# TensorE takes two gate blocks and the query and key of the next batch ahead of the last sixteen additions of an iteration

## The edit

On TensorE, the wait for x2T and the blocks 0 and 1 of `gate_up`, with `project` (query and key of the batch after) behind them, move from the head of an iteration to the end of the one before, in front of `add_y(b, 14)`, `add_kept(b, 3)` and `add_y(b, 15)`; for batch 0 they stay at the head. `gate_up` 3 goes ahead of `add_y(b, 2)`, `gate_up` 5 ahead of `add_y(b, 6)`, and `turn_xl` behind `add_y(b, 3)`. On ScalarE, `gate(b, 0)`, `copy_qk(b + 1)` and `gate(b, 1)` go further ahead among the decays, and the normalisation of x for the next attention goes behind them. The amount of work is the same.

```diff
--- before.py
+++ after.py
@@ -544,16 +544,16 @@
                 more = b < B - 1
                 decay(b, 0)
                 decay(b, 1)
+                gate(b, 0)
+                if more:
+                    copy_qk(b + 1)
+                decay(b, 2)
+                gate(b, 1)
                 if more:
                     normed(xl, (b + 1) * TB, 1, xl_ready)
-                decay(b, 2)
                 if b == HB:
                     save_y()
-                gate(b, 0)
                 decay(b, 3)
-                if more:
-                    copy_qk(b + 1)
-                gate(b, 1)
                 decay(b, 4)
                 gate(b, 2)
                 decay(b, 5)
@@ -1127,28 +1127,31 @@
                                          start=(i == 0), stop=(i == NI - 1))
                 last.then_inc(down_ps, 1)
 
+            def open_feed(b):
+                pe.wait_ge(xl2T_ready, b + 1)
+                gate_up(b, 0)
+                gate_up(b, 1)
+                if b < B - 1:
+                    project(b + 1)
+
+            open_feed(0)
             for b in range(B):
                 more = b < B - 1
-                pe.wait_ge(xl2T_ready, b + 1)
-                gate_up(b, 0)
-                if more:
-                    project(b + 1)
-                gate_up(b, 1)
                 if more:
                     energy(b + 1)
+                gate_up(b, 2)
                 if b == HB:
                     pe.wait_ge(y_saved, HB)
                     start_y(1)
-                gate_up(b, 2)
+                gate_up(b, 3)
                 add_y(b, 2)
-                gate_up(b, 3)
                 add_kept(b, 0)
+                add_y(b, 3)
                 if more:
                     turn_xl(b + 1)
-                add_y(b, 3)
                 gate_up(b, 4)
+                gate_up(b, 5)
                 add_y(b, 6)
-                gate_up(b, 5)
                 add_kept(b, 1)
                 if more:
                     turn_att(b + 1)
@@ -1168,11 +1171,11 @@
                     if b:
                         pe.wait_ge(zT_ready, b)
                     turn_x2(b + 1)
+                    pe.wait_ge(x2_ready, b + 1)
+                    open_feed(b + 1)
                 add_y(b, 14)
                 add_kept(b, 3)
                 add_y(b, 15)
-
-                pe.wait_ge(x2_ready, b + 1)
 
             pe.wait_ge(zT_ready, B - 1)
             turn_z(B - 1)
@@ -1269,6 +1272,7 @@
             pe.wait_ge(ld_keys, 32)
             pe.wait_ge(ld_exp, 32)
             pe.wait_ge(sz_ready, 2)
+            pe.wait_ge(x2_ready, B)
             turn_xn(0)
             queries(0)
             scores(0, 0)
```

## The program it belongs to

```
x = x + tanh(g_xattn[0]) * L0_xattn(layernorm(x), ctx)     # per batch: softmax(q k^T) mixes the rows
x = x + tanh(g_ffn[0])   * L0_ffn(layernorm(x))            # silu(gate) * up, then down; INTER = 704
x = x + tanh(g_xattn[1]) * L1_xattn(ctx, layernorm(x))     # Mamba: scan of 16 states over u(ctx)
x = x + tanh(g_ffn[1])   * L1_ffn(layernorm(x))            # product keys and 2048 experts

# L1_xattn, the scan:
state = state * exp(d_t * A) + (d_t * u_t) * B_t           # per channel (256) and state (16)
y_t   = sum over states of state * C_t
y     = (y + D * u) * silu(z)
```

## The kernel as it stood

| | before |
|---|---|
| median of 3 runs | 408.66 us |
| profiled execution, its own time | 408.88 us |
| span of its trace | 407.1 us |
| granted TensorE clock, mean of the span | 0.903 |
| TensorE matmul busy (PE) | 326.4 us, 80% |
| VectorE busy (DVE) | 306.0 us, 75% |
| ScalarE busy (ACT) | 146.3 us, 36% |
| GpSimd busy (POOL) | 139.2 us, 34% |

### Its profile

How to read it: one execution, slowest core, us unless ns; L and a number is a source line. 1 busy time by engine, 2 the same in 40 slices (tenths; PEclk the granted TensorE clock), 3 DMA queues, 4 the chain that set the end, 5 groups by cost and what they waited for, 6 DMA issues and landing times.

```text
span 407.1 us, 6258 instructions
## 1 busy us (share of the span) xinstructions
PE 326.4 (80%) x2216; PEld 265.1 (65%) x2216; DVE 306.0 (75%) x772; ACT 146.3 (36%) x258; POOL 139.2 (34%) x91
## 2 busy tenths in 40 slices
PE   5681878866986799658745797979977999999897
PEld 2210657646864697457535686768867889988786
DVE  3933679897989798989969397829993997699720
ACT  1339765543744556416353242200421123212200
POOL 5050149969586948676821600000000000000000
PEclk9685569996999699969996799999998999999999
DMA  7679004433233333322100001010201021002100
GB/s 195 219 260 369 29 30 163 145 103 105 103 105 103 103 105 104 103 104 80 52 0 2 0 1 40 2 41 0 66 10 31 2 64 25 13 0 65 40 2 26
DMA packets 21097, 30.62 MB, mean 75 GB/s; under 512 B 3096, under 2 KB 11376, under 8 KB 20816
## 3 DMA queue, kind: packets, MB, share of 16 engines
q1 hardware_dynamic: 17376, 25.11, 20.1%
q10 hardware_dynamic: 3456, 5.04, 3.6%
q0 software_dynamic: 240, 0.16, 0.2%
HBM read 25.97 MB, written 1.18 MB: 67 GB/s over the span
## 4 chain that ended last, share of the span: by engine, by line
PE 29%; DVE 15%; issue 3%; DMA 2%; SPq 2%; ACT 1%; POOL 0%; DVEq 0%; ACTq 0%; POOLq 0%
PE ps L1235 10%; PE ps L1215 7%; PE ps L1227 6%; PE ps L1202 2%; DVE sb_arena L957 2%; DMA sb_arena<-sb_arena 2%; SPq L304 2%; PE ps L1126 1%; PE ps L1188 1%; DVE sb_arena L859 1%; DVE sb_top L871 1%; DVE sb_topi L876 1%; DVE sb_arena L965 1%; DVE sb_eq L914 1%; DVE sb_eq L919 1%
## 5 line engine op out<-in xcount | busy, mean ns | idle before, releaser
L370 POOL TENSOR_TENSOR sb_arena<-sb_du,sb_arena 128x1024 f32<-128x1024 f32 x32 | 75.1, 2356 | 21.8 <-DVE ps L765 16.5
L1093 PE MATMUL ps<-sb_ident,sb_arena 128*128 128x128 f32 x256 | 41.5, 314 | 30.5 <-DVE sb_arena L778 29.4
L1093 PEld LDWEIGHTS ps<-sb_ident,sb_arena 128*128 128x128 f32 x256 | 34.3, 162 | 38.5 <-DVE sb_arena L778 34.7
L1235 PE MATMUL ps<-sb_e_up,sb_arena 128*128 128x256 f32 x256 | 57.1, 382 | 1.4 <-DVE sb_arena L859 1.4
L1215 PE MATMUL ps<-sb_arena,sb_e_down 128*128 128x256 f32 x256 | 56.0, 379 | 0.7 <-ACT sb_du L607 0.7
L1235 PEld LDWEIGHTS ps<-sb_e_up,sb_arena 128*128 128x128 f32 x256 | 48.1, 190 | 8.4 <-DVE sb_arena L859 1.6
L1215 PEld LDWEIGHTS ps<-sb_arena,sb_e_down 128*128 128x128 f32 x256 | 48.6, 190 | 7.4 <-ACT sb_du L607 0.9
L525 ACT ACTIVATE ps<-sb_delta,sb_A 128x512 f32<-128x512 f32 x64 | 42.9, 686 | 22.7 <-DVE sb_arena L778 19.3
L377 POOL TENSOR_TENSOR sb_arena<-sb_arena 128x1024 f32<-128x1024 f32 x16 | 37.6, 2352 | 20.9 <-DVE sb_arena L765 20.9
L765 DVE TENSOR_TENSOR_SCAN sb_arena<-ps,sb_arena 128x512 f32<-128x512 f32 x32 | 38.4, 1212 | 6.0 <-ACT ps L525 3.6
L859 DVE TENSOR_TENSOR sb_arena<-sb_arena,ps 128x2048 f32<-128x2048 f32 x8 | 18.3, 2287 | 29.7 <-PE ps L1227 29.7
(11 more groups left out here) (143 smaller groups left out, 500.1 us busy)
## 6 DMA issues: line engine op xcount, KB each, us to landing
sb_arena<-bc_scratch SPq DMA_DIRECT2D x64, 256.0 KB, 3.4
sb_arena<-sb_arena SPq DMA_DIRECT2D x32, 96.0 KB, 2.2
sb_e_down<-e_downT ACTq DMA_DIRECT2D x1, 2048.0 KB, 10.4
sb_e_up<-e_up ACTq DMA_DIRECT2D x1, 2048.0 KB, 17.9
sb_x<-x SPq DMA_DIRECT2D x1, 1024.0 KB, 8.4
out<-sb_delta SPq DMA_DIRECT2D x8, 128.0 KB, 1.7
sb_gate_w<-gate_wT SPq DMA_DIRECT2D x1, 704.0 KB, 8.3
sb_up_w<-up_wT SPq DMA_DIRECT2D x1, 704.0 KB, 9.3
```

The costliest lines, as they stand in the source:

```text
L370: pool.tensor_tensor(dBu[:, slot], du[:, :, half * HT:half * HT + HT], bbc[:, slot, :].unsqueeze(1).to_broadcast([P, NC, HT]), ALU.mult).t ...
L1093: last = pe.matmul(yT_ps[:, t // TB, t % TB, c * P:c * P + P], src[:, t * P:t * P + P], ident[:, :], is_transpose=True, start=False, stop= ...
L1235: last = pe.matmul(out_ps[s], GT[:, r, s * P:s * P + P], e_up[:, r, :], start=(r == 0), stop=(r == ROWS - 1))
```

## Forecast, written ahead of the run

The prediction took VectorE to set the pace in the loop, nearly without a gap. 408.7 - 7.7 (wait for the tanh) - 2 (wait for the mix) = 399.0 us, range 396.0 to 403.5.

## Timing with the edit

| | before | after |
|---|---|---|
| median | 409.1 us (4 runs, 407.1 to 410.5) | 395.6 us (4 runs, 390.9 to 397.1) |
| profiled execution, its own time | 408.88 us | 397.1 us |
| span of its trace | 407.1 us | 395.3 us |
| granted TensorE clock, mean | 0.903 | 0.917 |
| TensorE matmul busy | 326.4 us, 80% | 322.9 us, 82% |

The change makes the kernel faster: 13.5 us by the medians of all runs, 11.8 us by the two spans.

A forecast was written before the change was run, and what follows sets the result against it.

The forecast's parts named there:

- The boundaries: At the three boundaries between iterations, VectorE's wait for the tanh, so for TensorE's first gate blocks, goes: 7.7 us.
- The mix: In the attention, x1 waits 3.3 us for the mix on TensorE; 2 us counted, first iteration may keep its part.
- The way to end slower: Moved TensorE blocks at slow rate throughout hold up VectorE's row maximum about 4 us per boundary: 413 us; slower 0.03.

## Looking back

### Why the forecast had the mechanism right and the gain too small

**The boundaries: right, and the main cause.** The forecast said that VectorE's wait for the tanh, 7.7 us in total at the three boundaries between iterations, would go, since TensorE had been idle for 4 us ahead of additions that nothing early needs, and the gate blocks could run there. The wait is 0 after the change, and the stretches of the scan behind the boundaries are 8.2 us shorter (23.5 us, 31.7 before). With gate block 5 put back behind the additions of unit 6 and all else as changed the kernel still took 398.4 us against 407.8 of before, 9.4 us less, and kept these 8.2 us. This is where most of the time came from: the gate blocks of the next batch run in idle time of TensorE. No run has TensorE's move without ScalarE's new order. In the kernel before ScalarE's order was not the limit: the tanh at 141.21 us started when TensorE's gate block was done, after 1.47 us of idle time. That it would have become one is argued and not shown: in iteration 2 `save_y`, which stood ahead of the first tanh, waits for the additions that now come later, and starts at 134.16 us, where VectorE takes the tanh at 132.75.

**The mix: the step that failed, a term sized too small.** The second term of the forecast was VectorE's wait of 3.3 us for the mix, the attention's last product on TensorE, from which VectorE makes x1; 2 us of it were counted, as the first iteration was thought to be held by GpSimd. All three waits of 1.11 us went, the first iteration's too, and the stretch of the scan with x1 (units 8 to 12 of three iterations) fell by 7.9 us in the trace, from 36.5 to 28.6. Of the other 4.6 us 4.2 were not in the list of waits, because they lay in instructions that were busy: a statistics operation of 0.17 us that stands behind x1 had lasted 2.53, 1.53 and 1.53 us, always to the end of a GpSimd multiplication, and lasts 0.47, 0.43 and 0.44 us after the change. The Trainium skill, "SBUF — State Buffer", section "Who interferes with whom", has VectorE's second pair of ports shared with GpSimd, which scalar operations can take and reductions do not (on trn2); the trace agrees, since the same values as reductions never lasted over 0.161 us.

**What was given back: not foreseen.** 3.9 us of the 16.1 were lost again in the traced run. The forecast had no term for it. In the first iteration, 1.0 us: the scan waited 0.9 us for a decay that now stands behind the copy of query and key, whose projection has moved behind a second gate block:

```profile
62.05 0.47 ACT L438 ACTIVATE sb_qT<-ps,sb_bq 128x256 f32<-128x256 f32 x1 [2.89 <-PE ps L1020]
```

The order alone does not make this wait: with gate block 5 put back the opening is the same, TensorE's granted clock was 0.89 from 57 to 59 us instead of 0.50, and the scan did not wait. In iterations 1 and 2, 0.5 and 0.7 us: VectorE reached the decay of unit 13 before ScalarE had it (waits of 0.72 and 0.95 us, 0.22 in each before), as ScalarE first copies z, which TensorE turns behind the mix and `down_x2`. In the last, 1.6 us: TensorE ran the 24 matmuls of `down_x2` in 7.68 us, 6.03 before, behind 1.29 us of idle time, and the next scan waited 4.79 us for its decay, 3.15 before. The row of the timeline, and the stretch 186 to 189 us by engine (granted clock in the column before the last two):

```profile
186.43 7.68 PE L1126 MATMUL ps<-sb_down_w,sb_hdn 128*128 128x256 f32 x24 [1.29 <-DVE sb_hdn L787]
```

```profile
186.00:189.00 3.00, 2.57 (x6) 2.12 (x7) 2.91 (x4) 0.98 (x2) 1.59 (x2) 0.56 0.16 52
```

The granted clock there was 0.56, so mostly the lower of its two levels (1.2 of 2.4 GHz). The changed kernel with the statistics as reductions had the same 1.29 us of idle time ahead of these matmuls and ran them in 6.03 us, and the kernel before with gate block 5 moved alone had it too and took 7.72, so the drop does not belong to the order alone.

**The way to end slower: did not happen.** The forecast feared the moved blocks at half rate throughout, the additions late, and VectorE's row maximum held up. The first eight of the matmuls ran slowly (2.05 and 1.56 us for four), the rest at full rate; all 20 took 5.8 us, and the additions behind them 1.91 us instead of 3.67. The energies that the row maximum needs were computed from 133.0 us, the maximum began at 137.3, and nothing waited.

**The sum.** The forecast was a gain of 9.7 us, 7.7 and 2. In the traces the stretch from the first scan to the last became 12.2 us shorter: 8.2 at the boundaries and 7.9 with x1, less the 3.9. That the total is not further off is partly luck: the stretched statistics operations, which the forecast did not see, and the losses, which it had no term for, nearly cancel. With the statistics as reductions in both kernels, so that no such operation is held up in either, the change is worth 11.1 us there (11.7 by medians): 8.0 for the boundaries, 3.6 for the mix, 0.5 lost. So the discount on the mix, 2 taken and 3.6 measured even without the stretched operations, is the larger part of the miss that is shown. That the medians lie 13.5 us apart, and not 11.8 as the traced spans, is explained in part only: the first scan began at 59.44 us in the trace after and 58.56 before, and between 57.02 and 59.44 us in the six traces, though the change leaves the stage ahead of it alone. Only one execution after the change has a trace, 397.1 us of times from 390.9 to 397.1, and the mean granted clock does not put them in order (0.917 in it, 0.913 in 394.1 us, 0.929 in 390.9 us); whether the drop at `down_x2` makes a difference between them stays open.

**A theory of the study that fell.** The gain at the mix was thought to come from one swap, gate block 5 ahead of the additions of unit 6, by itself. With the swap alone the kernel took 406.0 us against 407.8, where 401.5 was expected, and only one of the three waits for the mix went. Without the swap, the rest of the change leaves that wait at 3.9 us. So it needs the swap and something of the rest. For iteration 2 the timeline of TensorE points to the earlier start: with the swap alone it began late and worked up to the mix without a gap, and VectorE still waited 0.61 us. For the first iteration no run shows which part of the rest it is.

### What to carry to other kernels

When an engine in strict program order stands idle in front of work that waits for a late producer, and its consumer wants other work whose inputs are already there, put that work first; the wait row gives the size of the gain, and here it came in full (7.7 us in the row, 8.2 measured). Look also at the busy rows of tiny instructions on the engine that sets the pace: a maximum fifteen times the median (2.53 us against 0.17) was hidden waiting here, and a shift of 1.2 us in the schedule, or a lucky miss, added or removed up to 2.2 us of it at one place. After such a gain the next wait behind it can grow, here from 3.6 to 7.4 us for a decay (part of it by a lower clock), so a sum of removed waits is not yet the change in time.

### What the runs showed of the hardware

A VectorE scalar operation on two elements per partition of memory lasted up to 2.53 us, and ended with GpSimd's running multiplication (2.35 us each), while VectorE's scans (1.20 to 1.23 us), its other statistics operations (0.41 to 0.43 and 0.15 to 0.18 us) and the same values as reductions (0.15 to 0.16 us) ran beside the same multiplications at their usual length. The Trainium skill, "VectorE: DVE Perf Modes", section "Mode 2×_2P — use both read ports for one tensor", describes how a scalar operation with one source in memory takes both read ports; the trace agrees in that operations of that form alone were caught, even at this size (unhindered 0.17 us, as a reduction 0.155).

The same 24 matmuls, after the same 1.29 us of idle time, took 6.03 us in one run and 7.68 and 7.72 us in two others, as the granted clock stayed at 1.00 or fell (0.56 and 0.51 in the first 3 us). In the other three runs the idle time was 0.53 us and they took 6.03 us.
